# Cross attention in fp32 on 32-row strips, two groups' outputs turned together on chip, and one written-out order from the self attention to the router

## The chip, the cores and the metric

The kernel runs on one core of a Trainium2 chip. The metric is the device time of one execution in microseconds (us), lower is better. TensorE (PE) multiplies, VectorE (DVE), ScalarE (ACT) and GpSimd (POOL) do the rest, and SyncE (SP) issues most DMAs. PE writes to PSUM, which has eight banks of 128 partitions by 512 fp32 columns.

## The reference

A decoder layer after the post-norm pattern, x of shape (2, 1024, 256), context of shape (2, 77, 256), 16 heads of 16 channels:

```python
x = _layernorm(x + _L0_attn_ref(x, ...))                  # causal self attention, gated queries
x = _layernorm(x + _L0_xattn_ref(x, ctx_1024, ctx_1024, mask, ...))
x = _layernorm(x + _L0_ffn_ref(x, ...))                   # shared SwiGLU + 2 of 16 routed experts
# _L0_xattn_ref:
qm, km, vm = _split_heads(q @ Wq.T + bq), _split_heads(k @ Wk.T + bk), _split_heads(v @ Wv.T + bv)
scores = jnp.einsum('bnlh,bnph->bnlp', qm, km) / sqrt(16); scores = jnp.where(mask, scores, -1e8)
out = einsum('bnlp,bnph->bnlh', softmax(scores), vm)      # then @ Wo.T + bo
```

The router picks the two highest of 16 scores, so everything before it is kept near fp32 precision.

## The kernel before

Each engine has one program in an order written out by hand; semaphores join them. Heads go in groups of four: 8 *pairs* (batch b, group g), NN = 8. Tokens go in 4 chunks of 512 (0 and 1 are batch 0).

**Front.** Projections of chunks 0 to 3 (PE L1019, L1030). Queries and keys are split into three bf16 parts, written to DRAM and read back as *stacks* of 96 rows (six copies of 16 channels), so that one bf16 matmul has nearly fp32 precision. The context's keys are split and stacked too (`split_context` L1242, `stack_context` L440).

**Self attention**, 12 steps a pair (`attention` L896, `step` L936). Per step: scores of four heads (L918, bf16, PSUM banks 2 to 5), exponentials of two heads at a time (ACT L754), and the values of two steps before (L931: fp32, four heads side by side in 32 columns each, banks 6 and 7). Between them PE makes *units* for the next pair (L866, L871), scores whose maxima DVE takes (L1305), in banks 0 and 1 by turns. An output is turned by DVE (`take_output` L1371, L1373), scaled by POOL (L614), turned back (`give_output` L1378), stored to DRAM (L418) and read back transposed to features (`load_output` L427). PE, DVE, ACT and POOL loop twice over three pairs (L985, L1420); pairs 0 and 7 stand outside. Pair 7 has no units; in its steps 0 to 7 one tile each of the output projection of batch 0 runs (`out_tile` L883, L885) with `add_tile` L1339 and `moments` L1325.

**Between the attentions.** normalise L1437, `turn` (PE transposes L1001, copied by ACT L772), cross query projection (L1060), bias (L1291), the same bf16 parts through DRAM into stacks for all pairs at once, the projections of chunks 2 and 3 (L885), then all cross units (L1081: 256 bf16 matmuls of 77 columns) with their maxima (L1463), turned and split into three bf16 rows.

**Cross attention**, the same `attention` with two steps a pair (chunks c = 0 and 1 of 512 queries), 77 keys, three pairs per loop turn; outputs again by DRAM. **After it** output projection, norm 2, `turn` and router logits (L1100). Then the shared FFN begins (first matmul L1124 at 535.90 us): two chunks, 47 expert tiles, two chunks, final norm.

## Time and profile before

| | us |
|---|---|
| median of 3 runs | 868.32 |
| lowest and highest | 867.36, 869.92 |
| the profiled execution | 870.15 |
| its span in the profile | 868.2 |
| PE busy | 748.6 (86%) |
| DVE busy | 488.8 (56%) |
| ACT busy | 297.8 (34%) |
| POOL busy | 182.8 (21%) |
| mean granted PE clock | 0.932 of 2.4 GHz |

An fp32 matmul is two records in the trace, and a record's time holds the end of its pipeline; what follows can start earlier. So the pace of matmuls is read from the start of one group to the start of the next, not from mean durations. "issue" is time in which an engine waits for nothing that the profile shows. Times are from the start of the span.

### The profile page before, as it was taken

What the parts mean: (1) busy time and instruction counts of PE and PEld (TensorE: products, weight loads), DVE (VectorE), ACT (ScalarE), POOL (GpSimd) and SP (SyncE); (2) the same over time, 40 slices, a digit from 0 to 9 for tenths busy, and PEclk for the clock granted to TensorE, in tenths of its full rate; (3) what the DMA queues carried; (4) which work ended last, traced back from release to release, by engine and by line L of the source; (5) the groups of instructions that cost most, each with busy time, mean ns of one, the idle gap of its engine ahead of it and who ended that gap; (6) DMA issues with size and microseconds to landing.
All of it is one profiled execution on the core that took longest, in us unless ns stands there. A gap on an engine that the chain in (4) does not pass through costs nothing.

```text
span 868.2 us, 12711 instructions
## 1 busy us (share of the span) xinstructions
PE 748.6 (86%) x3690; PEld 383.6 (44%) x3691; DVE 488.8 (56%) x1000; ACT 297.8 (34%) x462; POOL 182.8 (21%) x214
## 2 busy tenths in 40 slices
PE   5987688989789898958548979899999999989995
PEld 2643233333233332425323266465556666655563
DVE  2668687887778875457545676421134333332556
ACT  1531245546455456634106903011122222211221
POOL 4422021121211211232501200471000000017500
PEclk8998699999899999979657987999999999999998
DMA  9356323223122311126741369931022222213301
GB/s 263 122 172 197 80 86 116 82 62 123 63 85 80 103 50 63 62 70 160 185 96 42 137 204 349 348 107 42 1 71 87 85 89 86 85 63 106 103 24 49
DMA packets 66256, 95.45 MB, mean 110 GB/s; under 512 B 10932, under 2 KB 52737, under 8 KB 63876
## 3 DMA queue, kind: packets, MB, share of 16 engines
q1 hardware_dynamic: 58365, 82.72, 30.4%
q0 software_dynamic: 3072, 8.39, 3.0%
q10 hardware_dynamic: 4776, 3.82, 1.7%
q8 instruction: 20, 0.33, 0.2%
q14 instruction: 23, 0.19, 0.1%
HBM read 57.70 MB, written 36.81 MB: 109 GB/s over the span
## 4 chain that ended last, share of the span: by engine, by line
PE 68%; DVE 15%; DMA 6%; issue 6%; ACT 2%; SPq 1%; POOL 1%; DVEq 0%; PEld 0%; ACTq 0%; POOLq 0%; PEldq 0%
PE PS L1124 12%; PE PS L931 9%; PE PS L1166 9%; DVE tops L1305 8%; PE PS L866 6%; PE PS L1134 6%; PE PS L918 5%; PE PS L1185 5%; PE PS L885 3%; PE PS L1019 2%; DMA region_r<-xq_parts_d 2%; DMA xq_parts_d<-region_m 2%; DVE region_s L1371 1%; PE PS L1156 1%; PE PS L871 1%
## 5 line engine op out<-in xcount | busy, mean ns | idle before, releaser
L754 ACT ACTIVATE region_r<-PS 128x1024 f32<-128x1024 f32 (+3 forms) x224 | 176.2, 839 | 136.3 <-PE PS L918 135.5
L1305 DVE TENSOR_REDUCE tops<-PS 128x1 f32<-128x512 f32 (+3 forms) x304 | 188.5, 655 | 51.4 <-PE PS L871 29.8
L866 PE MATMUL PS<-region_r 96*128 96x512 bf16 (+3 forms) x384 | 118.0, 344 | 38.0 <-DVE tops L1305 31.6
L1124 PE MATMUL PS<-feat_b,region_s 128*128 128x512 f32 (+1 forms) x256 | 117.6, 605 | 0.8 <-DVE region_m L1631 0.8
L931 PE MATMUL PS<-region_r 128*32 128x512 f32 (+3 forms) x896 | 99.5, 518 | 0.4 <-ACT region_r L754 0.4
L918 PE MATMUL PS<-region_r 128*128 128x512 bf16 (+3 forms) x384 | 89.8, 331 | 5.4 <-DMA region_r<-region_r 4.5
L866 PEld LDWEIGHTS PS<-region_r 96*128 96x128 bf16 x384 | 33.5, 98 | 136.7 <-DVE tops L1305 121.7
L1166 PE MATMUL PS<-region_r,region_m 128*128 x188 | 88.7, 594 | 0.4 <-ACT region_m L816 0.4
L624 POOL TENSOR_SCALAR_AFFINE_SELECT region_r<-region_r 128x512 f32<-128x512 f32 x64 | 40.6, 635 | 207.0 <-ACT region_r L754 207.0
L1579 DVE TENSOR_TENSOR region_w<-region_m,PS 128x512 f32<-128x512 f32 x32 | 21.9, 687 | 99.8 <-PE PS L1124 99.8
L1124 PEld LDWEIGHTS PS<-feat_b,region_s 128*128 128x128 f32 x256 | 49.8, 195 | 51.8 <-issue 50.2
L693 POOL DMA_INDIRECT region_r<-slots_y_d,slots_u x32 | 30.6, 956 | 196.3 <-DMA slots_y_d<-region_m 186.8
L1622 DVE TENSOR_TENSOR region_m<-region_m,PS 128x256 f32<-128x256 f32 x47 | 19.8, 421 | 88.1 <-ACT region_m L822 88.1
L806 ACT ACTIVATE region_m<-PS 128x512 f32<-128x512 f32 x32 | 19.1, 597 | 145.2 <-PE PS L1124 145.2
L1134 PE MATMUL PS<-region_s,region_w 128*128 128x256 f32 x256 | 61.5, 387 | 2.8 <-issue 2.8
L1134 PEld LDWEIGHTS PS<-region_s,region_w 128*128 128x128 f32 x256 | 49.5, 194 | 22.1 <-issue 16.5
L1185 PE MATMUL PS<-region_r,region_m 128*128 x188 | 48.4, 380 | 1.5 <-DVE region_m L1626 1.5
L918 PEld LDWEIGHTS PS<-region_r 128*128 128x128 bf16 x384 | 32.4, 98 | 36.4 <-issue 11.3
L1185 PEld LDWEIGHTS PS<-region_r,region_m 128*128 128x128 f32 x188 | 35.6, 190 | 25.9 <-issue 23.4
L871 PE MATMUL PS<-causal_s,idb 128*128 128x128 bf16 (+2 forms) x176 | 44.7, 254 | 0.0
L595 POOL TENSOR_TENSOR region_m<-region_m 128x512 bf16<-128x512 f32 x24 | 28.4, 1196 | 76.8 <-ACT region_m L727 76.8
L1166 PEld LDWEIGHTS PS<-region_r,region_m 128*128 128x128 f32 x188 | 32.0, 190 | 23.4 <-issue 23.4
(142 smaller groups left out, 838.4 us busy)
## 6 DMA issues: line engine op xcount, KB each, us to landing
region_r<-in_rw_dram SPq DMA_DIRECT2D x12, 1024.0 KB, 12.4
region_r<-q_parts_d SPq DMA_DIRECT2D x48, 128.0 KB, 2.6
region_r<-k_parts_d SPq DMA_DIRECT2D x48, 128.0 KB, 2.7
slots_x_d<-region_m SPq DMA_DIRECT2D x8, 768.0 KB, 3.5
region_r<-xq_parts_d SPq DMA_DIRECT2D x12, 512.0 KB, 9.2
region_m<-slots_x_d SPq DMA_DIRECT2D x47, 128.0 KB, 2.0
slots_y_d<-region_m SPq DMA_DIRECT2D x47, 128.0 KB, 1.7
o_self_d<-region_s SPq DMA_DIRECT2D x16, 256.0 KB, 2.0
```

The costliest lines, as they stand in the source:

```text
L624: pool.affine_select(out=blk, in_=blk, pattern=[[0, GH], [1, P]], compare_op=ALU.is_ge, fill=zero, base=0, channel_multiplier=-1).then_inc ...
L693: pool.indirect_dma_start(out=gathered[:, t, k, :], out_offset=None, in_=slots_y_d, in_offset=bass.IndirectOffsetOnAxis(ap=slots_u[:, k, t ...
L754: act.activation(probs[0:A.keys, st % A.slots, 2 * hp:2 * hp + 2, q0:CH], PS[0:A.keys, 2 + 2 * hp:4 + 2 * hp, q0:CH], ACT.Exp, scale=SCALE ...
L866: mm = pe.matmul(bank[:, a * w:(a + 1) * w], q_st[0:A.max_rows, p, h0 + a, i * P:(i + 1) * P], k_st[0:A.max_rows, p, h0 + a, kc * CH:kc * ...
L871: mm = pe.matmul(out_, idb[:], causal_s[:, 0:nh, :], start=False, stop=True, skip_group_check=True)
L918: mm = pe.matmul(PS[0:A.keys, 2 + h, q0:CH], keys, queries, start=True, stop=True)
L931: mm = pe.matmul(PS[32 * h:32 * h + 32, 6 + c, q0:CH], v_st[:, p, j, h, :], weights[:, st % A.slots, h, q0:CH], start=(j == 0), stop=(st = ...
L1124: mm = pe.matmul(PS[:, 2 * (h % 2) + w, :], ws[:, k, h * P:(h + 1) * P], feat_b[:, k, bass.ds(n * CH, CH)], start=(k == 0), stop=(k == KD ...
L1134: mm = pe.matmul(PS[:, 4 + u, 0:D], hidT[:, (h - 1) % 4, u * P:(u + 1) * P], sw3_s[:, h - 1, :], start=(h == 1), stop=(h == hs))
L1166: mm = pe.matmul(PS[:, 2 + p, :], xs_T[:, p, k * P:(k + 1) * P], w, start=(k == 0), stop=(k == KD - 1))
L1185: mm = pe.matmul(PS[:, 6 + p, 0:D], xs_hT[:, p, k * P:(k + 1) * P], w, start=(k == 0), stop=(k == KD - 1))
L1305: v.tensor_reduce(tops[:, h0:h0 + nh, i, kc], PS[:, bank0 + k % 2, 0:nh * w].rearrange("p (a w) -> p a w", a=nh), AX.X, ALU.max).then_inc( ...
```

## The change

**Cross keys and queries.** No bf16 parts, no stacks, no DRAM. Weight columns are permuted so that a projected 128-row tile holds two groups: a strip of 32 rows for each head index, with 16 rows of group a = 0 and 16 of a = 1. `take_queries` writes the tile twice, each time with the other group's rows set to 0 by a per-row factor (ACT for tile m = 0, DVE for m = 1). `xk_all` has the keys of head h only in strip h (POOL, 16 small operations before the self attention); the strip's free rows carry the mask's fill and, by a small DMA, the negated maxima (`store_cross_tops`). A cross unit is one fp32 matmul of 128 rows by 128 queries over 4 x 77 = 308 columns; there are 64, each with one DVE reduce of 308 columns. Cross scores are four fp32 matmuls of 32 rows each, strip h into bank 2 + h; a step's scores wait for both exponentials of the step before.

**Outputs.** The value stack puts group a in columns 16a to 16a+15 of a head's 32, `scale_output` writes both groups' blocks into `o_both`, and `give_output` turns it once for two groups straight into `feat_a`. The DRAM tensors `o_self_d`, `o_cross_d`, `xq_parts_d`, `xk_parts_d` and their DMAs are gone.

**Order.** Loops over pairs are written out on all engines. Into pair 7 come: two projection tiles of batch 0 in each of steps 0 to 3, norm 1 at steps 5 and 6, `turn` at 7 and 8, cross query projection at 9 and 10, tiles 8 and 9 at 11. Then the units of cross pairs 0 and 1 and tiles 10 to 15; then 16 cross steps, with the units of pair x+2, the turns and projections of chunks 2 and 3 (steps 2 to 4), projection tiles of batch 0 (steps 9 to 12), norm 2 (13, 14). Everything that is neither scores nor values uses banks 0 and 1 in one common order (`banks_in_order`). The shared FFN's weights are loaded when the self attention's last scores are done.

The core of the diff:

```diff
-            def store_output(A, s, dst_d, n, c):
-                sync.wait_ge(s.o_ready, CPB * (n + 1) + (c + 1))
-                sync.sem_inc(sync_turn, 1)
-                dst = dst_d[bass.ds(n, 1), :, c * CH:(c + 1) * CH].rearrange("o r t -> (o r) t")
-                sync.dma_start(dst, o_nrm[:, c, :]).then_inc(s.o_stored[c], 16)
...
+            def store_cross_tops(x):
+                sync.wait_ge(*out_of_bank("tops", x))
+                b, m, a = pair_of(x)
+                for h in range(GH):
+                    row = 32 * h + HD * (1 - a)
+                    dst = xq[b][row:row + 1, a, m, :].rearrange("o (i t) -> o i t", t=P)
+                    src = xtops_T[QT * h:QT * (h + 1), x % 2:x % 2 + 1, :]
+                    sync.dma_start(dst, src).then_inc(xtop_in, 16)
...
+            sync.wait_ge(scores_ready, 2 * STEPS)
             for dst, src in ((sw1_s, sw1), (sw2_s, sw2)):
                 sync.dma_start(dst, src.rearrange("(k p) n -> p k n", p=P)).then_inc(shared_w_in, 16)
+            store_cross_tops(0)
             sync.dma_start(sw3_s, sw3.rearrange("(k p) n -> p k n", p=P)).then_inc(shared_w_in, 16)
+            for x in range(1, NN):
+                store_cross_tops(x)
...
+            for n in range(NN):
+                for st, (_, _, q0) in enumerate(SELF.steps):
+                    exponentials(SELF.ns * n + st, P, q0)
+                    if n == NN - 1 and st == 5:
+                        norm(n1, 0)
+                        norm(n1, 1)
+                    if n == NN - 1 and st in (7, 8):
+                        take_turned("turn1", st - 7)
+                    if n == NN - 1 and st in (9, 10):
+                        take_queries(st - 9, 0)
+            for e in range(CPB * NN):
+                exponentials(STEPS + e, SKV, 0)
+                if e == 1:
                     norm(n1, 2)
                     norm(n1, 3)
+                if e in (2, 3):
+                    take_turned("turn1", e)
+                if e in (3, 4):
+                    take_queries(e - 1, 0)
+                if e == 13:
+                    norm(n2, 0)
+                    norm(n2, 1)
+            take_turned("turn2", 0)
+            take_turned("turn2", 1)
+            norm(n2, 2)
+            norm(n2, 3)
+            take_turned("turn2", 2)
+            take_turned("turn2", 3)
...
+            def free_bank(*name):
+                k = BANK_USE[name]
+                if k < 2:
+                    pe.wait_ge(unit_taken, (SELF.nu + 1) * NN)
+                else:
+                    pe.wait_ge(bank_taken[k % 2], k // 2)
+                return k % 2, bank_filled[k % 2]
...
+            def cross_units(x, tiles):
+                b, m, a = pair_of(x)
+                for i in tiles:
+                    if i % TPC == 0:
+                        pe.wait_ge(*out_of_bank("xq", CPB * b + i // TPC, m))
+                    bank, filled = free_bank("unit", x, i)
+                    pe.matmul(PS[:, bank, 0:GH * SKV], xq[b][:, a, m, i * P:(i + 1) * P], xk_all[:, x, :],
+                              start=True, stop=True).then_inc(filled, 1)
...
+            def cross_scores(e):
+                x, c = divmod(e, CPB)
+                b, m, a = pair_of(x)
+                pe.wait_ge(xtop_in, 16 * GH * (x + 1))
+                pe.wait_ge(exp_done, 2 * (STEPS + e))
+                for h in range(GH):
+                    mm = pe.matmul(PS[0:SKV, 2 + h, :], xk_all[32 * h:32 * h + 32, x, h * SKV:(h + 1) * SKV],
+                                   xq[b][32 * h:32 * h + 32, a, m, c * CH:(c + 1) * CH], start=True, stop=True)
+                    if h % 2:
+                        mm.then_inc(scores_ready, 1)
...
+                    if n == NN - 1:
+                        if st == 0:
+                            pe.wait_ge(small_in, SMALL)
+                        if st < TPC:
+                            if st % 2 == 0:
+                                pe.wait_ge(o_ready, final_of(3, st // 2) + 1)
+                            out_tile("add1", 2 * st)
+                            out_tile("add1", 2 * st + 1)
+                        if st in (7, 8):
+                            turn(n1, "turn1", st - 7)
+                        if st in (9, 10):
+                            project_queries(st - 9)
+                        if st == 11:
+                            pe.wait_ge(o_ready, final_of(7, 0) + 1)
+                            out_tile("add1", 8)
+                            out_tile("add1", 9)
...
+            pe.wait_ge(xk_step, 2 * GH * B)
+            values_of(NN - 1, SELF.ns - 2)
+            cross_units(0, range(TPC))
+            values_of(NN - 1, SELF.ns - 1)
+            cross_units(0, range(TPC, QT))
+            out_tile("add1", 10)
+            out_tile("add1", 11)
+            turn_cross_tops(0)
+            cross_units(1, range(QT))
+            pe.wait_ge(o_ready, final_of(7, 1) + 1)
+            for t in range(12, 16):
+                out_tile("add1", t)
+            for e in range(CPB * NN):
+                x, c = divmod(e, CPB)
+                cross_scores(e)
+                if c == 0 and x + 1 < NN:
+                    turn_cross_tops(x + 1)
+                if e == 3:
+                    turn(n1, "turn1", 3)
+                if e == 4:
+                    project_queries(3)
+                if x + 2 < NN:
+                    cross_units(x + 2, range(TPC * c, TPC * c + 2))
+                if e:
+                    cross_values(e - 1)
+                if x + 2 < NN:
+                    cross_units(x + 2, range(TPC * c + 2, TPC * c + 4))
+                if e == 2:
+                    turn(n1, "turn1", 2)
+                if e == 3:
+                    project_queries(2)
+                if 9 <= e < 13:
+                    if e % 2:
+                        pe.wait_ge(o_ready, OUTPUTS // 2 + final_of(3, e // 2 - 4) + 1)
+                    out_tile("add2", 2 * (e - 9))
+                    out_tile("add2", 2 * (e - 9) + 1)
+                if e == 15:
+                    turn(n2, "turn2", 0)
+            cross_values(CPB * NN - 1)
+            turn(n2, "turn2", 1)
...
+            for c in range(CPB):
+                pe.wait_ge(o_ready, OUTPUTS // 2 + final_of(7, c) + 1)
+                for t in range(TPC * (CPB + c), TPC * (CPB + c + 1)):
+                    out_tile("add2", t)
+            pe.wait_ge(o_taken, CPB + 2 * OUTPUTS)
+            router_logits(0)
+            router_logits(1)
+            turn(n2, "turn2", 2)
+            router_logits(2)
+            turn(n2, "turn2", 3)
+            router_logits(3).then_inc(logits_ready, 1)
...
+            def give_output(o):
+                n, c = divmod(o, CPB)
+                b, m, a = pair_of(n % NN)
+                if a:
+                    v.wait_ge(o_scaled, o + 1)
+                    v.transpose(feat_a[:, m, b * S + c * CH:b * S + (c + 1) * CH], o_both[:, c, :]).then_inc(o_ready, 1)
...
+            take_cross_units(0, range(TPC))
+            take_output(OUTPUTS - 1)
+            take_cross_units(0, range(TPC, QT))
+            add_two(n1, "add1", 10)
+            aggregate(n1, 2)
+            give_output(OUTPUTS - 1)
+            take_cross_tops(0)
+            take_cross_units(1, range(QT))
+            add_two(n1, "add1", 12)
+            add_two(n1, "add1", 14)
+            aggregate(n1, 3)
+            for e in range(CPB * NN):
+                x, c = divmod(e, CPB)
+                if c == 0 and x + 1 < NN:
+                    take_cross_tops(x + 1)
+                if e == 4:
+                    take_queries(3, 1)
+                if x + 2 < NN:
+                    take_cross_units(x + 2, range(TPC * c, TPC * c + 2))
+                if e:
+                    take_output(OUTPUTS + e - 1)
+                if x + 2 < NN:
+                    take_cross_units(x + 2, range(TPC * c + 2, TPC * c + 4))
+                if e == 2:
+                    normalise(n1, 2)
+                    normalise(n1, 3)
+                if e == 3:
+                    take_queries(2, 1)
+                if 9 <= e < 13:
+                    v.wait_ge(bias_added, 1 + (e - 9) // 2)
+                    add_two(n2, "add2", 2 * (e - 9))
+                if e in (10, 12):
+                    aggregate(n2, e // 2 - 5)
+                if e == 14:
+                    normalise(n2, 0)
+                    normalise(n2, 1)
+                if e:
+                    give_output(OUTPUTS + e - 1)
+            take_output(2 * OUTPUTS - 1)
+            v.wait_ge(bias_added, NCH)
+            add_two(n2, "add2", 8)
+            give_output(2 * OUTPUTS - 1)
+            add_two(n2, "add2", 10)
+            aggregate(n2, 2)
+            add_two(n2, "add2", 12)
+            add_two(n2, "add2", 14)
+            aggregate(n2, 3)
+            normalise(n2, 2)
+            normalise(n2, 3)
```

## Rows read from the trace of the kernel before

**Rows 1.** Windows of core 0; stretch, then each engine's busy us, clock, DMA

```profile
374.00:386.00 12.00, 3.76 (x15) 2.86 (x16) 9.93 (x13) 1.56 (x3) 7.67 (x3) 0.65 0.36 118
386.00:421.00 35.00, 25.02 (x83) 14.14 (x81) 19.36 (x49) 11.65 (x22) 6.82 (x6) 0.94 0.64 160
421.00:461.00 40.00, 22.53 (x257) 16.88 (x257) 25.93 (x37) 1.52 (x3) 10.44 (x8) 0.50 0.44 102
461.00:499.00 38.00, 35.64 (x193) 9.01 (x193) 21.91 (x44) 34.19 (x35) 9.83 (x20) 0.93 0.29 101
499.00:536.00 37.00, 30.19 (x165) 26.48 (x161) 23.13 (x80) 7.05 (x14) 1.24 (x2) 0.84 0.82 264
```

**Rows 2.** Chain that ended last, self attention: start us, us, what

```profile
194.34 0.86 PE PS L918 x4
...
228.58 0.86 PE PS L918 x4
...
231.42 2.88 issue
...
267.90 0.86 PE PS L918 x4
```

**Rows 3.** Timeline of POOL and DVE in the self attention: start us, us, instruction

```profile
102.00 0.63 POOL L624 TENSOR_SCALAR_AFFINE_SELECT region_r<-region_r 128x512 f32<-128x512 f32 x1 [23.97 <-ACT region_r L754]
...
184.25 0.70 DVE L1378 STREAM_TRANSPOSE region_s<-region_s 128x512 f32<-128x512 f32 x1
```

**Rows 4.** Timeline of PE in self pair 7

```profile
344.47 1.12 PE L918 MATMUL PS<-region_r 128*128 128x512 bf16 x4
...
347.80 1.06 PE L931 MATMUL PS<-region_r 128*32 128x512 f32 x8
...
348.80 1.13 PE L885 MATMUL PS<-region_w,feat_a 128*128 128x256 f32 x4
...
370.69 2.78 PE L931 MATMUL PS<-region_r 128*32 128x512 f32 x24
```

**Rows 5.** Timeline of PE between the attentions

```profile
398.51 3.69 PE L885 MATMUL PS<-region_w,feat_a 128*128 128x256 f32 x16 [1.04 <-DVE rows L1339]
...
404.52 3.70 PE L1060 MATMUL PS<-feat_b,region_w 128*128 128x512 f32 x8 [0.74 <-ACT feat_b L772]
...
408.06 1.04 PE L1001 MATMUL PS<-idf,rows 128*128 128x128 f32 x8
```

**Rows 6.** Groups by form: line engine op tiles xcount | busy us, mean ns

```profile
L1305 DVE TENSOR_REDUCE tops<-PS 128x1 f32<-128x384 f32 x64 | 34.2, 553 | 9.9 <-PE PS L871 8.4
L1371 DVE STREAM_TRANSPOSE region_s<-PS 128x512 f32<-128x512 f32 x32 | 22.7, 711 | 20.4 <-PE PS L931 20.2
L614 POOL TENSOR_TENSOR region_s<-region_s 128x256 f32<-128x256 f32 x32 | 19.8, 620 | 71.0 <-DVE region_s L1373 71.0
L1339 DVE TENSOR_TENSOR rows<-PS,rows 128x256 f32<-128x256 f32 x32 | 12.1, 418 | 17.4 <-PE PS L885 17.4
L772 ACT ACTIVATE feat_b<-PS 128x512 f32<-128x512 f32 x16 | 9.0, 591 | 17.9 <-PE PS L1001 17.8
L766 ACT ACT_TABLE_LOAD x5 | 6.4, 1283 | 0.1
L1291 DVE TENSOR_SCALAR region_m<-PS,bq_s 128x512 f32<-128x512 f32 x8 | 5.9, 748 | 6.9 <-issue 4.2 <-PE PS L1060 2.7
```

**Rows 7.** Timeline of PE in the cross attention

```profile
471.09 1.09 PE L918 MATMUL PS<-region_r,region_s 128*77 x4
...
472.11 1.06 PE L931 MATMUL PS<-region_r 128*32 128x512 f32 x8
```

**Rows 8.** Timeline of PE ahead of the shared FFN

```profile
518.93 1.85 PE L1100 MATMUL PS<-router_s,feat_b 128*128 128x16 f32 x16
...
535.90 6.37 PE L1124 MATMUL PS<-feat_b,region_s 128*128 128x512 f32 x8
```

**Rows 9.** Page, part 6: the small DMAs of the self maxima, us to landing

```profile
region_r<-region_r SPq DMA_DIRECT2D x24, 8.0 KB, 1.9
```

1047 lines of the change are left out of this document (449 added, 598 removed).

## The prediction

> **What bounds the kernel now.** I read the windows of each stage first, then the chain of waits, then the timeline at the joints between stages. The shared FFN starts at 535.90 [rows 8] and its 332 us to the end have no changed line that matters, so the question is when that matmul starts. Behind the last self values lie five stretches [rows 1]: 12 us with PE busy for 3.8 (an output through DRAM, normalise, pads), 35 us of projections and parts with 25.0, 40 us of cross units with 22.5 at a granted clock of 0.50, the cross attention, 38 us with ACT busy for 34.2, and 37 us up to the router. The units are paced by DVE's reduces and by transfers, the cross attention by ACT. Inside the self attention PE and DVE pass two banks to and fro; a pair takes 228.58 - 194.34 = 34.24 us [rows 2].
>
> **Up to pair 7.** Two gains. The loop's jump back is on the chain with 2.88 us of issue, and PE runs slower behind it: that pair took 267.90 - 228.58 = 39.32 against 34.24 [rows 2]. Written out, the jump and its 5.1 us go; the first three pairs of the loop body are straight code of the same length as what is added and run without such a stall, so I take 0 for fetching more code. `give_output` is halved; one of a pair's two runs between unit reduces that the chain passes through [rows 3], the other while PE turns maxima. Four even pairs by 0.63 are 2.5 us. The removed DMAs and the context's stacks were hidden: nothing on the chain waits for them. POOL's 16 new operations on 308 columns, by L614's 0.62 us for 256 columns [rows 6] about 0.75 us each, need 12 us; POOL idles 23.97 us there [rows 3], cover for twice the price; at three times it the mask of pair 0's first step would come some 12 us late. Sum: pair 7's first scores at 344.47 - 7.6 = 336.9 [rows 4].
>
> **Pair 7 (A).** Before, its twelve steps take 27.1 us, from 344.47 to 371.6, which lies inside the values of 370.69 (24 records, three groups, the last two behind the steps) [rows 4]. PE sets them: scores 0.9, values 1.0 (347.80 to 348.80), a tile 0.9 (16 records in 3.69). The eight tiles are only shifted to steps 0 to 3: those four cost 13.3, then step 4 costs 2.1. At step 5 ACT swaps to the square root and back: two table loads of 1.28 and two small operations of 0.3 [rows 6] stand before the exponentials of step 6. PE has only 0.95 + 1.6 us of work there and waits 2.4; the norm has to be ready for step 7's turn, which then starts at once. Steps 7 and 8 get a turn each, 8 transposes in 1.04; steps 9 and 10 a query projection each, 8 records in 3.44 (3.70 with the last one's tail); step 11 two tiles, 1.8 [rows 5]. Walked from step 5's start: its exponentials end at 1.2, the norm at 3.1, the table is back at 4.4, the exponentials of step 6 end at 5.5; step 7's scores can start between its two halves, at 4.95; values and turn to 7.7; step 8 with its turn to 10.35; steps 9 and 10 (scores 0.9, values 0.8 to 1.0, projection 3.44) to 15.6 and 20.95; step 11 to 24.7. ACT's copies (0.59 each, two for each turned or projected half) fit between its exponentials. A = 13.3 + 2.1 + 24.7 = 40.1.
>
> **Units of pairs 0 and 1, tiles 10 to 15 (B).** The trace has no matmul of 308 fp32 columns. Bounds for one: 0.43 us, that of 256 (two records, half of a tile), and 0.86, that of 512 (a quarter of 3.44) [rows 5]; passes scale with columns, so 0.52. Its reduce: between 0.42 (L1339, 256 columns) and 0.55 (L1305, 384) [rows 6]; I take 0.48. With two banks, fill, drain, reduce and release make 1.25 us for two, so 0.62 to 0.65 a unit. Values 2.0, eight units around the last output (take 0.71, reciprocal 0.25 on DVE between them) 5.2, tiles 10 and 11 1.8, then 3.4 of waiting, since DVE has two adds, two statistics, an aggregate, a turn and the maxima before it frees the second bank; seven more units 4.5, four tiles 3.6. B = 20.5. The maxima's row needs four small DMAs, 1.9 us to landing each [rows 9], and has 8 us. On SP's queue the shared weights now stand ahead of it: two loads of 1 MB before pair 0's maxima (some 12 us, in which they must land), one before pair 1's (9 us). If they don't, PE waits for the difference, once or twice; from pair 2 on nothing is in the way, and the maxima of pair x+1 have two steps, 8.7 us.
>
> **Cross steps (C).** The main unknown is the four score matmuls on 32 rows each; no row has such strips. Lower bound: four value matmuls, side by side in columns, start 1.00 us ahead of the next group (347.80, 348.80) [rows 4]. Upper bound: four fp32 matmuls of 512 columns one after another, 3.44 [rows 5]. I take 1.0, as the column strips of the same width are the nearest kind. The Trainium skill (TensorE: Matmul & The Clock Gate, Part 3) reports 3.07 times for four row tiles of 512 columns, not 4; by it the scores would take 3.44 / 3.07 = 1.12, 2 us more in all, an estimate. A step to 11 is then scores 1.0, four units 2.05, values 1.0, and 0.3 for the weight load that each change between strips and the full array exposes (scores and values start 1.02 apart, values and what follows 1.00, not 0.86 [rows 4, 7]): 4.35. ACT needs 2 x 0.98 (34.19 us for 35 instructions [rows 1]), DVE 4 x 0.48 + 0.71 + 0.25 + half of 0.70 = 3.2; both are hidden, so ACT is no longer the bound. Against this speaks a rule of the Trainium skill (TensorEngine Tiling (Array Packing), Key Properties): a change of tiling mode drains the engine. A step has four changes; if each cost 0.23, by which the 1.09 of four score records outlast their 0.86 [rows 7], instead of the 0.14 seen, that is 4 x 16 x 0.09 = 6 us more, an estimate.
>
> Exceptions: step 2 waits for normalise and turns, 7.85. Step 3 has a turn, then units whose banks ACT frees only after its exponentials (1.5 us of waiting), then a projection of 3.44 behind DVE's reduces: 11.25. Step 4 again 3.44, and a bank that DVE frees after two operations of 0.75 [rows 6]: 9.65. Steps 9 to 11 have two tiles each (1.8), and DVE, with two adds and two statistics more, frees a bank 0.5 us late: 6.65. From step 12 no units cover the chain scores, both exponentials, next scores: 1.0 + 0.2 + 2.0 = 3.3 a step; step 12 with two tiles 4.5; step 14 pays ACT's table swap and waits, 5.2; step 15 to its values 4.3. C = 8.7 + 7.85 + 11.25 + 9.65 + 17.4 + 20.0 + 4.5 + 3.3 + 5.2 + 4.3 = 92.2.
>
> **To the router (D).** Turn 1.05 and eight tiles by 0.9; tile 12 waits for the last output (0.2 + 0.71 + 0.25 + 0.1 + 0.62 + 0.1 + 0.70, and two adds that stand ahead on DVE), so the tiles end at 9.45; logits of two chunks by 1.85 [rows 8] to 13.15, normalise of chunks 2 and 3 beside it; turn, copies, logits twice 7.75. The last part is turn 1.05, one copy with its wait 0.9 to 1.0, logits 1.85, twice. D = 21.0 against 37 [rows 1], since all but the last chunk's output is there already.
>
> **The sum.** 336.9 + 40.1 + 20.5 + 92.2 + 21.0 = 510.7 for the first shared matmul, 25.2 us ahead of 535.90. The profiled execution took 870.15, 1.8 over the median of the runs shown; it becomes 845.0, and against the median 868.3 - 25.2 = 843.1. 17.6 of the 25.2 come from behind 344.47: 191.4 become 173.8. Less than the idle of the old stretches promises, because 64 fp32 units take 33 us of PE where 256 bf16 ones had 22.5, and the cross steps become PE-bound.
>
> **Rivals.** *Strips run one after another.* For: no row shows row strips, and they would need four banks written at once. Against: column strips overlap fully. Price 2.44 a step, in 16 steps 39, less some 3 where PE waits for DVE anyway: 879, slower. It turns at 25.2 / 16 = 1.6 us more than 1.0, so at 2.6 us for a step's four scores. *The common order of two banks binds.* Some 110 fills share banks 0 and 1, with DVE or ACT in strict order behind; if each costs 0.15 us more than my walk has, 17 us: 860. For: the self units already show DVE and PE alternating. Against: in steps to 11 DVE has 1.1 us to spare. *The waits are covered,* because DVE and ACT reach them earlier than I walk. If the waits in pair 7 (2.4), in B (3.4) and in steps 2 to 4 (some 7) are half as long, and the bank waits of D vanish, it is 12 to 18 us less: 828; the first shared matmuls, 6.37 for what takes 3.43 at the full clock, could give 3 more. *Clock.* Should units and strips leave PE at half clock as the old units did [rows 1], B and C lose tens of us. Their matmuls are four times as long, so I hold it unlikely.
>
> **How the numbers follow.** Forecast 0.60 (833 to 853), serial strips 0.13, banks 0.12, covered waits 0.12, clock 0.03. The range 822 to 864 holds the forecast and most of banks and covered waits, some 0.8; it leaves out serial strips and clock. Under 0.3% this kernel's runs can't be told from no change. Faster: 0.60 + 0.12 + three quarters of banks, 0.81. Same 0.03. Slower 0.16.
>
> **What would show it.** A self pair of 34 us with no 39 one, and pair 7's first scores at 337. Pair 7 40 us, with PE idle about 2.4 after step 5 for ACT. Eight score records of 32 rows starting 1.0 us ahead of what follows; 3.4 there would be serial strips. Steps 5 to 8 at 4.35, the last at 3.3 with ACT closing the wait. First L1124-like matmul at 511. If PE's idle is spread over many short waits for DVE's reduces, the banks bind. It is wrong if the clock falls under 0.9 in B or C.

## The result, and the profile after

| | before | changed |
|---|---|---|
| median | 869.12 us (4 runs) | 857.65 us (4 runs) |
| lowest, highest | 867.36, 870.08 | 853.22, 860.42 |
| ratio, 95% interval | | 0.9854, 0.9817 to 0.9891 |
| profiled execution, span | 870.15, 868.2 | 853.22, 851.3 |

The change gains 11.5 us by the medians, 1.1 to 1.8% by the interval; I had forecast 25.2 us. The profiled execution is the quickest of the four, two others took 860.2 and 860.4. What they differ in comes out with e6, below.

The same stages as in [rows 1] and [rows 4], cut at the joints of the changed kernel (windows; stretch, length, busy us of PE, PEld, DVE, ACT and POOL, granted clock, DMA share, GB/s): pair 7, units and tiles, cross steps, turns and router, routing.

```profile
337.85:377.61 39.76, 36.77 (x217) 17.63 (x217) 16.25 (x44) 26.30 (x37) 10.96 (x12) 1.00 0.05 12
377.61:398.07 20.46, 18.32 (x75) 9.92 (x74) 14.00 (x36) 0.00 (x0) 0.62 (x1) 1.00 0.36 134
398.07:494.03 95.96, 86.16 (x433) 34.67 (x432) 58.50 (x147) 43.11 (x50) 13.90 (x17) 0.96 0.01 2
494.03:518.47 24.44, 22.08 (x125) 19.63 (x121) 11.62 (x41) 5.35 (x9) 0.62 (x1) 0.78 0.80 256
518.47:536.19 17.72, 12.93 (x21) 5.63 (x22) 12.63 (x29) 4.14 (x5) 0.43 (x1) 0.73 1.10 348
```

PE is busy for 86.2 of the cross steps' 96.0, ACT for 43.1 only: the bound has moved to PE, as forecast. The old half-clock stretch of 40 us [rows 1] is gone. But the last two lines, the turns with the router and the routing, stand at 0.78 and 0.73.

| stretch | forecast | measured |
|---|---|---|
| pair 7's first scores | 336.9 | 337.85 |
| pair 7 (A) | 40.1 | 39.76 |
| units of pairs 0, 1 and tiles (B) | 20.5 | 20.46 |
| cross steps (C) | 92.2 | 95.96 |
| to the first shared matmul (D) | 21.0 | 24.44 |
| first shared matmul | 510.7 | 518.47 |
| from there to the shared expert's first down-projection (551.40 - 535.90 before) | 15.5, as before | 17.72 |

The chain that ended last shows the pace of the self pairs, with four pairs between these two pieces:

```profile
148.68 2.38 DVE tops L1270 x4
...
284.39 2.38 DVE tops L1270 x4
```

The timeline of the changed kernel where C goes wrong and behind it (start, duration, instruction; what ended the idle time before it stands in brackets):

```profile
398.07 1.10 PE L919 MATMUL PS<-region_m,region_r 32*77 32x512 f32 x8
399.10 0.33 PE L911 MATMUL PS<-idf,region_r 128*128 128x128 f32 x1
...
481.61 1.28 ACT L697 ACT_TABLE_LOAD   x1
...
481.73 1.10 PE L919 MATMUL PS<-region_r 32*77 32x512 f32 x8 [1.17 <-ACT region_r L691]
...
483.40 1.28 ACT L691 ACT_TABLE_LOAD   x1
...
486.77 1.81 PE L919 MATMUL PS<-region_r 32*77 32x512 f32 x8 [2.94 <-ACT region_r L691]
...
488.51 1.94 PE L929 MATMUL PS<-region_r 77*32 77x512 f32 x8
...
490.38 1.97 PE L885 MATMUL PS<-idf,rows 128*128 128x128 f32 x8
...
506.83 1.33 PE L885 MATMUL PS<-idf,rows 128*128 128x128 f32 x8
508.93 3.56 PE L1057 MATMUL PS<-router_s,feat_b 128*128 128x16 f32 x16 [0.78 <-ACT feat_b L703]
512.33 1.95 PE L885 MATMUL PS<-idf,rows 128*128 128x128 f32 x8
515.06 3.57 PE L1057 MATMUL PS<-router_s,feat_b 128*128 128x16 f32 x16 [0.78 <-ACT feat_b L703]
...
518.71 1.28 ACT L746 ACT_TABLE_LOAD   x1 [3.79 <-PE PS L1057]
```

The first step's scores on strips start at 398.07 and what follows at 399.10: 1.03. In step 14 PE waits 2.94 for ACT, which swaps tables for norm 2's square root and back. Behind that step 15's four scores last 1.81 instead of 1.10, its values 1.94 instead of 1.06, its turn 1.97 instead of 1.09: the lower clock. The last two groups of logits, of 16 columns, take 3.56 and 3.57 where [rows 8] has 1.85. And the sigmoid's table is loaded at 518.71, behind the last logits, which end as the first shared matmul starts at 518.47. In the kernel before, one group of logits was at half too, and the table was loaded beside it, 3.5 us ahead of its end:

```profile
532.44 1.28 ACT L800 ACT_TABLE_LOAD   x1
...
532.47 3.59 PE L1100 MATMUL PS<-router_s,feat_b 128*128 128x16 f32 x16 [0.69 <-ACT feat_b L772]
```

### The profile page after: what moved, and what is told of

Read it like the earlier page. It is cut to its first block, busy times and chain, and to the rows that moved or that the text cites. A ratio compares the mean times of both kernels' runs of the same rounds, so it can differ in the third digit from the quotient of the medians.

```text
span 851.3 us, 11382 instructions
## 1 busy us (share of the span) xinstructions
PE 763.2 (90%) x3606; PEld 383.3 (45%) x3633; DVE 474.1 (56%) x1008; ACT 296.0 (35%) x456; POOL 179.2 (21%) x212
## 4 chain that ended last, share of the span: by engine, by line
PE 73%; DVE 17%; issue 4%; ACT 3%; DMA 2%; SPq 1%; POOL 0%; another core or an unknown queue 0%; DVEq 0%; ACTq 0%
PE PS L1093 13%; PE PS L1135 10%; DVE tops L1270 9%; PE PS L856 8%; PE PS L812 6%; PE PS L1103 6%; PE PS L1154 5%; PE PS L904 3%; PE PS L874 3%; PE PS L842 3%; PE PS L947 2%; PE PS L929 2%; PE PS L919 2%; PE PS L894 2%; DVE region_r L1350 2%
## 5 line engine op out<-in xcount | busy, mean ns | idle before, releaser
L1093 PE MATMUL PS<-feat_b,region_r 128*128 128x512 f32 (+1 forms) x256 | 118.6, 609 | 0.8 <-DVE region_m L1616 0.8
L842 PE MATMUL PS<-region_r 128*128 128x512 bf16 (+3 forms) x361 | 83.8, 325 | 8.8 <-DMA region_r<-region_r 4.4
L856 PE MATMUL PS<-region_r 128*32 128x512 f32 (+3 forms) x768 | 81.8, 498 | 0.0
L1093 PEld LDWEIGHTS PS<-feat_b,region_r 128*128 128x128 f32 x256 | 50.1, 196 | 52.3 <-issue 50.8
L1103 PE MATMUL PS<-region_r,region_w 128*128 128x256 f32 x256 | 59.9, 379 | 2.0 <-issue 2.0
L1103 PEld LDWEIGHTS PS<-region_r,region_w 128*128 128x128 f32 x256 | 48.6, 190 | 20.9 <-issue 15.7
L561 POOL TENSOR_TENSOR region_r<-region_r 128x256 f32<-128x256 f32 x32 | 19.8, 620 | 141.6 <-DVE region_r L1353 141.6
L817 PE MATMUL PS<-causal_s,idb 128*128 128x128 bf16 (+2 forms) x173 | 43.1, 249 | 0.0
```

Of the source, the lines that this page charges most:

```text
L817: mm = pe.matmul(out_, idb[:], causal_s[:, 0:nh, :], start=False, stop=True, skip_group_check=True)
L842: mm = pe.matmul(PS[:, 2 + h, q0:CH], k_st[:, n % RING, h, j * P:(j + 1) * P], q_st[:, n % RING, h, c * CH + q0:(c + 1) * CH], start=True, ...
L856: mm = pe.matmul(PS[32 * h:32 * h + 32, 6 + c, q0:CH], v_st[:, n % 2, j, h, :], probs[:, st % SELF.slots, h, q0:CH], start=(j == 0), stop= ...
L1093: mm = pe.matmul(PS[:, 2 * (h % 2) + w, :], ws[:, k, h * P:(h + 1) * P], feat_b[:, k, bass.ds(n * CH, CH)], start=(k == 0), stop=(k == KD ...
L1103: mm = pe.matmul(PS[:, 4 + u, 0:D], hidT[:, (h - 1) % 4, u * P:(u + 1) * P], sw3_s[:, h - 1, :], start=(h == 1), stop=(h == hs))
```

## The experiments

e1 and e3 to e8 change one thing each in the changed kernel, e2 adds to e1, and e9 to e15 build on e3. A *filler* is a spare matmul that nobody reads. Steps and stretches are read from each run's own timeline of PE, from the start of one group to the start of another.

**e1: fillers in the waits of steps 13 and 14.**

```diff
+ def fill_wait(count):
+     for u in range(2):
+         pe.wait_ge(*out_of_bank("add2", 6 + u))
+     for u in range(count):
+         pe.matmul(PS[:, u % 2, :], wxo_s[:, 0, 0:P], feat_a[:, 0, 0:CH], start=True, stop=True)
...
+                if e in (13, 14):
+                    fill_wait(1 if e == 13 else 3)
```

> Adds one spare 512-column fp32 matmul behind the values matmuls of cross step 13 and three behind those of step 14 (0.9 us each at full clock), into the two banks that stand free there, where TensorE waits 1.17 and 2.94 us for ScalarE's exponentials and table loads. Nothing reads them. My theory is that TensorE's clock falls to half because it waits there: then step 15 (scores 1.81, values 1.94, turn 1.97 in the changed kernel) runs at full clock (1.1, 1.1, 1.1), step 15 takes about 4.7 instead of 7.26 us, and the profiled time falls by 2 to 3 us to about 850.5 to 851.5; if the low clock of the router's logits (3.6 us for 16 matmuls) comes from the same waits, by 3 more. Rival: the level is set by something other than what TensorE does in those waits; then step 15 stays near 7.3 us, the fillers at half clock cost up to 2 us where they outlast the waits, and the time is 853 to 855. If the 5 to 7 us between the quicker and the slower executions of the changed kernel come from those same waits, they shrink; if not, they stay.

Median 854.72 (853.60 to 856.31). Timeline of PE in e1, steps 14 and 15:

```profile
488.54 2.84 PE L938 MATMUL PS<-feat_a,region_w 128*128 128x512 f32 x6
491.55 1.10 PE L919 MATMUL PS<-region_r 32*77 32x512 f32 x8 [0.17 <-ACT region_r L691]
492.58 1.06 PE L929 MATMUL PS<-region_r 77*32 77x512 f32 x8
493.58 1.09 PE L885 MATMUL PS<-idf,rows 128*128 128x128 f32 x8
...
495.71 1.09 PE L885 MATMUL PS<-idf,rows 128*128 128x128 f32 x8
```

Step 14 is 5.04 long as in the changed kernel, the fillers lie in its wait. Step 15, with its values, takes 495.71 - 491.55 = 4.16 instead of 7.26, at full clock. So the low clock of step 15 comes from PE's idle in steps 13 and 14, and costs 3.1 us here. e2, with the same fillers, repeats the 4.16; the profiles of e5, e6, e7 and e8, with the waits as they were, have step 15's first values at 1.92 to 1.94, as the changed kernel. In e4, whose wider scores leave waits of 0.21 and 0.74 only, they take 1.07 with no filler at all. From 495.71 to the first shared matmul (520.11) it is 24.40, the changed kernel's 24.44: the tail's low clock is another matter. This profiled execution was 4.8 us late at step 0 already (402.86), so its total of 854.83 missed the 850.5 to 851.5 that I expected, and tells less than the step does. The four executions span 2.7 us instead of 7.2.

**e2: fillers in the tail too.** The same matmul into bank 2 between the logits of chunks 0 and 1, behind those of chunk 1, and behind each of the last two turns.

> The fillers of the run before and four more of the same size in the tail: one each between the logits of chunks 0 and 1, behind those of chunk 1, behind the turn of chunk 2 and behind the turn of chunk 3 (the last two stand where TensorE waits 0.8 us for ScalarE's copy; the first two cost 0.9 us each unless a wait covers them). If the long run of 32 matmuls of 16 columns and the waits for the copies let the clock fall, the logits of chunks 2 and 3 go from 3.56 to about 1.85 us for 16 and the turn of chunk 3 from 1.95 to 1.05: minus 4.3 us for at most 2 us of filler, so 2 to 4 us below the first run, and first shared matmul near 512 to 514 instead of 518.5. If the clock has another cause there, the logits stay at 3.6 and the run is 1 to 3 us slower than the first.

Median 855.43. The last two logits groups fall to 1.93, the last turn to 1.07. But the two fillers among the logits took 1.10 and 2.05 and stood in no wait, and behind the second the turn of chunk 2 took 1.64, so the clock fell there for a while all the same. It is 23.55 from the same point to the first shared matmul, against e1's 24.40, where I had expected 2 to 4 us less. The last logits can run at full clock; the price was nearly the gain.

**e3: batch 0's second block ahead.**

```diff
+EARLY_ADDS = {8: (0,), 9: (1, 2), 10: (3,)}
+EARLY_TURNS = {13: 0, 14: 1}
...
-                if e == 13:
+                if e == 10:
                     norm(n2, 0)
                     norm(n2, 1)
...
-                if e == 14:
+                if e == 12:
                     normalise(n2, 0)
                     normalise(n2, 1)
```

> Batch 0's second block one step or two ahead: output tiles in cross steps 8, 9 (four) and 10 instead of 9 to 12, ScalarE's two square roots behind the exponentials of step 10 instead of 13, VectorE's normalising in step 12 instead of 14, the two turns in steps 13 and 14 instead of in step 15 and behind it. Steps 9 to 11 take 6.8 us on TensorE and ScalarE works 1.9 of them, so the table swap (1.28 twice and 0.5) lies under TensorE there. Theory that the stall for the swap and the clock that follows are what step 14, step 15 and part of the tail cost too much: step 14 falls from 5.04 to about 3.3, step 15 from 7.26 to about 3.5 (its turn of 2 us gone, values at full clock), one turn of 1.1 leaves the tail: 5 to 8 us less, 845 to 848 in the profile. Rival, that the length of steps 12 to 15 is set by the two passes of exponentials with no room beside them: then only the swap's 1.7 comes back, 851. Other side: the four tiles in step 9 hold up the order of the two banks and the gain is given back in steps 8 to 10: 853 and above.

Median 851.35 (850.36 to 853.34), 6.3 below the changed kernel's, though the profiled 851.00 misses the 845 to 848 that I expected. ACT and PE in e3:

```profile
469.05 1.28 ACT L701 ACT_TABLE_LOAD   x1
...
474.82 1.28 ACT L695 ACT_TABLE_LOAD   x1
476.11 1.93 ACT L695 ACTIVATE region_r<-PS 77x1024 f32<-77x1024 f32 x2
...
481.44 1.10 PE L923 MATMUL PS<-region_r 32*77 32x512 f32 x8 [0.90 <-ACT region_r L695]
...
487.97 1.10 PE L923 MATMUL PS<-region_r 32*77 32x512 f32 x8
```

Steps 12 to 14 take 3.25, 3.27 and 3.26, with the turns in them, at full clock. Steps 8 and 9 got longer by 2.3 and 1.7 for the tiles they took over, so up to step 15's scores nothing is gained: 88.57 from step 0, against 88.70. From there to the first tile of chunk 2 it is 4.66 (487.97 to 492.63) instead of 8.69, since the two turns are gone from there and what is left runs at full clock. Together, from the first cross score to that tile, it is 93.23 instead of 97.39. So 4.2 of the 6.3 us are seen in this stage; the other 2.1 no stage shows, and executions differ by more. The swap (at 469 and 474.8, with ACT waiting 3.9 us for DVE between) stands beside PE's units and costs PE 0.82 in front of step 12.

**e4: scores on whole operands instead of strips.**

```diff
-  mm = pe.matmul(PS[0:SKV, 2 + h, :], xk_all[32 * h:32 * h + 32, x, h * SKV:(h + 1) * SKV],
-                 xq[b][32 * h:32 * h + 32, a, m, c * CH:(c + 1) * CH], start=True, stop=True)
+  mm = pe.matmul(PS[0:SKV, 2 + h, :], xk_all[:, x, h * SKV:(h + 1) * SKV],
+                 xq[b][:, a, m, c * CH:(c + 1) * CH], start=True, stop=True)
```

> The four scores matmuls of a cross step read all 128 rows of keys and queries instead of a strip of 32 each (the rows outside a head's strip are zero in the keys' block, so the sum is the same). In the changed kernel four strips take 1.03 us from the first score to what stands behind; at the price of four whole 512-column matmuls (3.44 us bound in the prediction, or 3.6 by the shared expert's 0.9 each) a step gets 2.4 us longer where TensorE is the bound: 16 x 2.4 = 38 us, 890. If instead the exponentials (1.93 us a step) or the two banks' order set the length of the twelve steps with units, part is covered: in steps 5 to 8 and 12 to 15 the cycle of scores and exponentials takes the matmuls' time in full, so no less than 8 x 2.4 = 19 us, 872, is expected in any case. If strips run no quicker than whole operands, the time stays at 853 to 858.

Median 884.50, ratio to before 1.0181 (1.0162 to 1.0199). PE in e4, step 0:

```profile
398.88 3.60 PE L919 MATMUL PS<-region_m,region_r 128*77 128x512 f32 x8
402.32 0.27 PE L911 MATMUL PS<-idf,region_r 128*128 128x128 f32 x1
```

3.44 for what the strips do in 1.03: the upper bound of the prediction, to the digit. From step 0 to step 15 it is 117.78 instead of 88.70, 29 us. Steps 5 to 11 lose 2.2 each, steps 3 and 4 1.4 and 1.6, and step 14 only 0.3, where ACT's table swap covers it. Without the strips the change would be a loss of 1.8%.

**e5: the wait for the zeroed slots away from the sigmoid.**

```diff
             take_turned("turn2", 1)
+            act.wait_ge(zeroed, 16 * NN)
             norm(n2, 2)
...
-            act.wait_ge(zeroed, 16 * NN)
             act.wait_ge(logits_ready, 1)
```

> ScalarE's wait for the zeroed slots stands ahead of the square roots of chunks 2 and 3 instead of directly ahead of the wait for the logits. In the changed kernel the sigmoid's table load (1.28 us) starts at 518.71, 0.24 us behind the last logits, and the sigmoid ends 1.9 us behind them; in the kernel before, with no other wait ahead of that for the logits, it was loaded at 532.44, 3.5 us ahead of them. Theory: a table load goes in front of the function but behind a wait that stands by itself; then the load moves under the logits, the sigmoid starts 1.3 us earlier and first down-projection of the shared expert with it: 1.3 us less, 852 in the profile if the front is the same. Rival: the place of the load has another cause, or the routing chain is not what TensorE waits for: time within 0.3 us of the changed kernel's and the load still behind the logits.

Median 854.36 (851.99 to 860.33). ACT in e5:

```profile
523.30 1.28 ACT L746 ACT_TABLE_LOAD   x1
...
527.03 0.38 ACT L746 ACTIVATE region_m<-PS 128x256 f32<-128x256 f32 x1 [2.45 <-PE PS L1057]
```

The load lies 3.5 us ahead of the last logits' end (526.83) again, as in the kernel before, and from first shared matmul to first down-projection it takes 543.26 - 526.83 = 16.43 instead of 17.72: 1.3, as expected. The total can't show it, since the executions differ by 8 us.

**e6: the exponential's table ahead of pair 0.** One exponential of a single column behind the issue of the rows' load.

> One exponential of a single column, behind ScalarE's issue of the rows' load and ahead of pair 0. In the changed kernel the exponential's table load starts at 99.59, 1.1 us behind the first scores, and the first exponential at 100.89, 2.4 us behind them; in the kernel before it was loaded at 91.44 and the first exponential starts 1.05 us behind the scores. The profiled executions of the changed kernel and of the first runs differ by up to 5 us in the stretch from pair 0's scores (98.5, 97.8, 99.8) to pair 7's first output tile (339.9, 343.1, 345.0), and there alone; the granted clock of 80 to 120 us is 0.74 in the quicker and 0.62 in the slower ones. Theory: the late table load leaves TensorE idle in pair 0's first steps, and whether its clock then stays at half for some more steps is what the executions differ in; with the load early the spread of 7 us (853.2 to 860.4) shrinks to under 2 and the median falls by 2 to 4 us. Rival: the clock of pair 0 falls for the 4.4 us wait for the transfer of the top rows, which stays: then nothing but at most 0.4 us is gained and the spread stays.

Median 858.40 (855.05 to 861.90). The load moved to 78.78 and the first exponential came 1.14 us behind the scores (2.41 in the changed kernel), but nothing was gained and the spread is as wide. My theory of the spread is refuted. What the executions do differ in shows in windows of pair 0 (the third number from the right is the granted clock), of the changed kernel first:

```profile
100.00:104.00 4.00, 3.27 (x19) 1.50 (x17) 2.97 (x6) 2.82 (x3) 0.63 (x1) 0.84 0.69 215
104.00:108.00 4.00, 3.40 (x23) 1.13 (x24) 3.98 (x8) 2.17 (x4) 1.05 (x2) 1.00 0.79 279
108.00:112.00 4.00, 3.52 (x29) 1.23 (x29) 3.28 (x7) 1.09 (x2) 1.41 (x3) 1.00 0.05 18
```

and of e1, whose code is the same up to there:

```profile
100.00:104.00 4.00, 3.80 (x18) 1.68 (x17) 2.98 (x6) 2.15 (x3) 0.63 (x1) 0.50 0.73 203
104.00:108.00 4.00, 3.88 (x16) 1.63 (x15) 3.06 (x5) 1.54 (x4) 0.63 (x1) 0.50 0.71 266
108.00:112.00 4.00, 3.64 (x13) 0.59 (x12) 1.98 (x3) 0.74 (x1) 0.63 (x1) 0.50 0.00 0
```

PE is busy in nearly all of e1's windows and stays at half. The clock comes back at about 101 us in the one and at about 113 in the other. From pair 0's first scores to pair 7's first tile the profiles give 241.4 to 241.9 us where it is back by about 104, 242.9 to 243.0 where between 105 and 109 (e7 apart), and 245.1 to 245.2 where between 113 and 115: 3.8 us. Behind step 14 there is a second such place: from step 15's scores to the first shared matmul it is 31.7 in the changed kernel, 29.7 in e6, 33.6 in e5, 34.1 in e8, a range of 4.4, while all of them have step 14's wait of 2.9. The two together span more than the 7.2 us between the changed kernel's own executions.

**e7: every output turned again.** `give_output` runs for even pairs too, from the unscaled block, and its result is written over later.

> Every output is turned again (the even pairs' too, from the unscaled block, and written over by the odd pair's later): 14 transposes of 0.69 us more on VectorE, 8 in the self pairs and 6 to 8 in the cross steps. My prediction put 2.5 us on halving them, all in the self pairs, where VectorE's reduces of the units come last; the cross steps were to hide theirs beside TensorE. So 2.5 us more than the changed kernel, 856 to 860. If they were hidden in the self pairs too the time is the same; if each counts in full, 8 x 0.69 = 5.5 more.

Median 858.81. Its pair 0 got its clock back at about 108 us, as e8's did, so these two compare: from first scores to pair 7's first tile (PE, e7, then e8)

```profile
98.67 1.04 PE L842 MATMUL PS<-region_r 128*128 128x512 bf16 x2 [4.38 <-DMA region_r<-region_r]
...
343.52 1.99 PE L874 MATMUL PS<-region_w,feat_a 128*128 128x256 f32 x8
```

```profile
99.34 1.03 PE L843 MATMUL PS<-region_r 128*128 128x512 bf16 x2 [4.39 <-DMA region_r<-region_r]
...
342.32 1.99 PE L875 MATMUL PS<-region_w,feat_a 128*128 128x256 f32 x8
```

244.85 against 242.98: halving the turns is worth 1.9 us there, and 0.3 in steps 0 to 11 (76.47 against the changed kernel's 76.19). I had 2.5 for the first and nothing for the second.

**e8: a shorter reduce of the cross units** (80 columns of 308 are read, so the maxima are of part of the keys).

> VectorE's reduce of a cross unit reads 80 columns instead of 308 (the maxima are then of part of the keys, so the outputs move in their last digits only as long as exp does not overflow): about 0.25 us instead of 0.49, 64 times. If the order of the two shared banks sets the pitch of the units (0.68 us measured, where TensorE's matmul takes 0.62 and the cycle is matmul, reduce, matmul into the same bank), the pitch falls to about 0.62 and the eight-unit runs of batch 0 by some 0.5 us each; in the steps with units 48 x 0.06 = 3 us at most. If TensorE's own time is the bound there, nothing changes: within 0.5 us of the changed kernel. If VectorE is what steps 3 and 4 (11.2 and 10.0 us) wait for, these two get shorter by 1 us.

Median 855.76. The reduce falls from 465 to 230 ns. The stretch of the first 16 units gets 1.4 us shorter (18.04 against 19.47 from the first unit to step 0), steps 0 to 11 1.5 together, 0.24 in those that have it. Steps 1 and 4 to 8 don't move. So halving the reduce frees 2.9 us in all. What the two banks would cost with no reduce at all this run can't say, but in six of the twelve steps DVE's reduce is not what PE waits for.

**e9: chunk 0's logits between the tiles of chunks 2 and 3** (on e3, the kernel with batch 0's block ahead).

```diff
                     out_tile("add2", t)
-            pe.wait_ge(o_taken, CPB + 2 * OUTPUTS)
-            router_logits(0)
-            router_logits(1)
+                pe.wait_ge(o_taken, CPB + 2 * OUTPUTS)
+                router_logits(c)
```

> On top of the run with batch 0's second block ahead (e3): the router's logits of chunk 0 stand between the output tiles of chunks 2 and 3, those of chunk 1 behind them, as in the kernel before, where runs of 16 matmuls of 16 columns alternated with tiles and kept 1.85 us until the last two. In e3 the 32 in one run take 3.64 us at full clock and everything behind them is at half (logits 3.57, turn 1.95, logits 3.57). Theory: the unbroken run of small matmuls ahead of the waits for the copies is what lets the clock fall in the tail; apart, the logits of chunk 2 go back to 1.85 and the turn of chunk 3 to 1.05: 1.7 to 4.3 us less than e3 between the first of these tiles and the first shared matmul (22.84 us in e3), less up to 1.2 us that chunk 3's norm comes later: 19.5 to 21.5. Rival: the waits for ScalarE's copies (0.8 us each) and the turns do it, whatever stands ahead: 22.5 to 24.

Median 852.63. From the first of these tiles to the first shared matmul 517.43 - 493.80 = 23.63, where e3 has 22.84; I had expected 19.5 to 21.5. The turn and the logits of chunk 2 take 1.90 and 3.57, at half. So the clock is low there without an unbroken run of 32.

**e10: the last two turns together** (on e3).

```diff
             turn(n2, "turn2", 2)
+            turn(n2, "turn2", 3)
             router_logits(2)
-            turn(n2, "turn2", 3)
```

> On top of e3: the turn of chunk 3 directly behind that of chunk 2, then the logits of chunks 2 and 3, so that one of the two waits for copies is covered by logits. In e3: turn 504.03, logits 505.93, turn 509.34, logits 512.06, shared 515.47. With the same half clock behind the first turn: turn, 1.9, turn 1.95, logits 3.57 with the copies beside them, logits 3.57: 0.8 us less than e3. If the shorter waits keep the clock up as well, up to 4 us less.

Median 851.28, the same as e3. The stretch is 21.17 instead of 22.84, so 1.7 were gained there in the profiles: two waits, 0.83 and 0.78 in e3, became one of 0.25, where I had counted one. The medians don't show it. The turn of chunk 3 is at half (1.97) with only that wait of 0.25 us ahead of it: covering the waits did not keep the clock.

**e11: fillers ahead of pair 0** (on e3): eight bf16 matmuls in the 4.4 us wait for the top rows.

> On top of e3: eight bf16 matmuls of 512 columns (0.43 us each at half clock) between the turn of pair 0's tops and pair 0's first scores, in the 4.4 us for which TensorE waits for the top rows' transfer; nothing reads them. In the profiled executions so far the clock is at half from about 80 us and comes back between 101 and 114 us, with nothing else different, and the time from pair 0's first scores to pair 7's first tile goes with it (241.4 us in the changed kernel's profile, 245.2 in e1 and e2, 243.0 in e3 and e4). Theory: it is this wait that keeps the clock down into pair 0; with the fillers pair 0 runs at full clock in every execution, the stretch is 241.0 to 241.5, the executions lie within 1 us of each other, and the median falls 1.5 to 2 us below e3 (851.35). Rival: the fillers at half clock are not what brings the level back, then spread and median are those of e3 (850.4 to 853.3).

Median 852.14 (850.70 to 854.94). Refuted: the eight took 3.6 us at half clock, the clock is still at half when pair 0 begins, and the spread stays. Why it comes back at times up to 14 us apart I leave open.

**e12: e3, e5 and e10 together.**

> The three changes of order together: batch 0's second block ahead (e3), ScalarE's wait for the zeroed slots ahead of the last square roots (e5), the last two turns together (e10). If they add up, e3's median 851.35 less 1.3 for the sigmoid's table and 0.8 for the covered wait: 849.2, range 847.5 to 851. If the routing chain's 1.3 us and the turns' 0.8 hide each other (both end in the same sigmoid, one behind the other, so they should not), 850.

Median 849.26 (847.48 to 849.67), where I had expected 849.2. In its profile the clock held until about 514, so the last turn took 1.15 and the logits of chunks 2 and 3, in one group, 4.28 where e10 has 6.85. The order of PE's work there is e10's: when the clock falls differs too. And from first shared matmul to first down-projection it is 15.50, which is 2.2 below the changed kernel's, where e5's reordering explains 1.3: here the clock was full behind PE's wait for DVE, without any filler. The expected sum held neither of these, so that the median met it is in part luck.

**e13: fillers in the tail's two waits alone** (on e3; each is one fp32 matmul of 512 columns, as in e2).

```diff
             turn(n2, "turn2", 2)
+            fill_tail()
             router_logits(2)
             turn(n2, "turn2", 3)
+            fill_tail()
```

> On top of e3: one spare 512-column fp32 matmul behind the turn of chunk 2 and one behind the turn of chunk 3, 0.9 us each at full clock, where TensorE waits 0.83 and 0.78 us for ScalarE's copy; none between the logits. In e3 both logits groups behind are at half (3.57 us each). In e2 four fillers, two of them among the logits, brought both to 1.93. If the two waits are what lets the clock fall in the tail, the logits of chunks 2 and 3 fall to 1.85 to 1.95 and the stretch from the first of these tiles to the first shared matmul (22.84 us in e3) to about 19.5. If the small matmuls and the turns themselves are, the fillers alone don't hold it: the clock falls in or behind the turn of chunk 2 as before, the fillers take 1.8 to 2 us at half, and the stretch is 23.5 to 25.

Median 849.33 (848.90 to 849.85), 2.0 below e3. PE in e13:

```profile
505.64 1.07 PE L889 MATMUL PS<-idf,rows 128*128 128x128 f32 x8
506.55 1.02 PE L1065 MATMUL PS<-feat_a,region_w 128*128 128x512 f32 x2
507.54 1.93 PE L1060 MATMUL PS<-router_s,feat_b 128*128 128x16 f32 x16
509.32 1.07 PE L889 MATMUL PS<-idf,rows 128*128 128x128 f32 x8
510.23 1.02 PE L1065 MATMUL PS<-feat_a,region_w 128*128 128x512 f32 x2
511.23 1.93 PE L1060 MATMUL PS<-router_s,feat_b 128*128 128x16 f32 x16
513.00 3.68 PE L1102 MATMUL PS<-feat_b,region_r 128*128 128x512 f32 x8
```

The stretch is 18.75 instead of 22.84: 4.1 us for two matmuls that nobody reads. The medians differ by 2.0 only; in e13's profile the tiles start 1.6 us later than in e3's, and the routing behind is 0.7 longer (17.75 against 17.05). With the fillers in the waits everything in this stretch runs at full clock. In e10, where turns and logits stood in the waits instead, it did not, so the waits alone may not be the cause; with e12 against e10 in mind, one profile of each can't settle what is.

**e14: e13 and e5 together; e15: four fillers while DVE chooses the experts.**

```diff
                 pe.wait_ge(scores_done, 1)
+                for u in range(4):
+                    pe.matmul(PS[:, 4 + u % 2, :], sw1_s[:, 0, 0:P], feat_b[:, 0, 0:CH], start=True, stop=True)
                 pe.wait_ge(counted, 1)
```

> The last run (e13: batch 0's second block ahead, a spare matmul in each of the two waits for copies) with ScalarE's wait for the zeroed slots ahead of the last square roots (as e5). e5's table load moved ahead of the logits and took 1.3 us out of the routing chain. If that adds, the median is 849.33 less 1.3: 848.0, range 847.3 to 848.8, and from the first shared matmul to the first down-projection 16.4 instead of 17.75. If the routing chain has slack on TensorE's side, it stays at 849.3.

> The run before with four spare 512-column fp32 matmuls between the first half of chunk 0's hidden products and the count of tokens, where TensorE waits 4 to 6 us for VectorE's choice of experts and comes back at half clock (counts 1.19 and 1.06, the next eight products 4.4 to 5.1 instead of 3.6 in the changed kernel and most runs). If the wait is the cause, the counts take 0.67 and 0.60 and the eight products 3.60: first shared matmul to first down-projection 14.5 to 15.3 instead of 16.4, median 846.3 to 847. If the four (3.7 us) outlast the wait, as much is lost as gained: 848.

e14: median 847.99, where I had expected 848.0, but its six runs lie between 842.9 and 852.0, and the time alone tells nothing; the routing stretch is 16.41, against 17.75 in e13. e15: median 845.65 (845.51 to 852.19, five of six under 847.5), ratio to before 0.9743 (0.9716 to 0.9770). PE in e15:

```profile
518.14 3.60 PE L1087 MATMUL PS<-feat_b,region_r 128*128 128x512 f32 x8
522.69 0.70 PE L1090 MATMUL PS<-region_m,before_s 128*128 128x256 f32 x2 [0.95 <-DVE region_m L1525]
523.22 0.59 PE L1091 MATMUL PS<-region_m,ones_s 128*128 128x256 f32 x2
523.65 3.60 PE L1104 MATMUL PS<-feat_b,region_r 128*128 128x512 f32 x8
530.05 1.97 PE L1114 MATMUL PS<-region_r,region_w 128*128 128x256 f32 x8 [2.80 <-issue]
```

The counts of tokens (L1090, L1091) take 0.70 and 0.59 at full clock, and from the first shared matmul (514.62) to 530.05 it is 15.43, the forecast's 15.5 (for this run I had expected 14.5 to 15.3). So of the routing stretch's miss 1.3 was the table load and 1.0 the clock behind PE's wait for DVE. That second part is the pattern of an execution too: e12 has 15.50 there without the four fillers. e15 beats both kernels.

## Why the prediction was wrong

The sign and the new bound came as forecast, but the gain was 11.5 instead of 25.2 us. The mechanism that failed is the same in three places: I priced PE's waits as idle time only, and took the work behind them at full clock. The median lies inside my range and close to the 860 of the rival *banks*, but not by that rival's cause; that is luck. Point by point:

- **Up to pair 7.** The pairs now take 33.9 us (four from 148.68 to 284.39 on the chain), none 39: the jump's cost went, as forecast. Missed by 0.95. The halved `give_output`, sized at 2.5, measured 1.9 (e7), and pair 0's first scores start 0.44 later than before (98.48 against 98.04).
- **A and B.** Missed by 0.3 and 0.0. In B two errors cancel: the first eight units took 5.49 instead of 5.2 and the last seven 4.75 instead of 4.5 (0.68 each), and the stretch from the end of tile 11 to those seven, sized at 3.4 of waiting, took 2.79. The reduce was 0.47 (0.48 in the forecast).
- **Strips.** 1.03 against 1.0; *serial strips* is out. e4 prices the rival at 29 us where I had 36, since PE's waits for ACT and DVE cover more of it. Steps 5 to 8 took 4.58 on average where the forecast had 4.35; in two of the four 0.17 is the turn of the next maxima (441.00 to 441.16), which the sum of a step left out. The Trainium skill's figure for four row tiles (TensorE: Matmul & The Clock Gate, Part 3) is 3.07, which gave 1.12, an estimate; here the ratio is 3.44 / 1.03 = 3.3, and the measured one decides. The Trainium skill's rule that a mode change drains the engine (TensorEngine Tiling (Array Packing), Key Properties) would have made steps 5 to 8 4.71 long, an estimate. Part of that may be in the 4.58, but no run prices the drain by itself.
- **Common order of two banks.** Not what failed: C without step 15 missed by 0.8 us only, and halving the reduce frees 2.9 (e8). *Covered waits*: not seen; steps 2 to 4 came at 7.55, 11.17 and 10.03 against 7.85, 11.25 and 9.65. This rival's price of 12 to 18 us doesn't come out of its terms either: half of 2.4, 3.4 and 7 is 6.4, and D by its own figures has some 3.2 of waiting.
- **The step that failed in C** is "step 15 to its values 4.3". I took the full clock. It took 7.26, which is 3.0 of the 3.8 us that C missed by, and e1 gives 4.16 with the waits ahead of it filled. I had the wait itself ("step 14 pays ACT's table swap and waits, 5.2", measured 5.04), and did not follow what it does to PE's clock. The rival *Clock* asked for half clock in all of B and C, and I gave it 0.03; that it would fall at single places was no rival of mine, and my sign for it, a clock under 0.9 in B or C, does not catch it: they stand at 1.00 and 0.96.
- **The step that failed in D** is "turn 1.05, one copy with its wait 0.9 to 1.0, logits 1.85, twice". The last turn took 1.95 and both logits groups 3.56 and 3.57. From start to start this part took 518.47 - 506.83 = 11.64 instead of 7.75, so 3.9 too long, and what stands ahead of it 12.80 instead of 13.15: with rounding, the 3.4 that D missed by. [Rows 8] showed such logits at 1.85, but a group at half clock (532.47, above) stood close behind in that trace. e13 brings this part back to 7.36 with fillers alone (505.64 to 513.00). What lets the clock fall there stays open.
- **"No changed line that matters" behind 535.90.** A wait was added in front of the sigmoid, and its table load went behind the logits: 1.3 us (e5). With the clock, 1.0 (e15), the routing stretch was 2.2 longer. Behind it the rest took 315.1, 1.7 less than before; 1.6 of that is the first down-projection, which was at half before (3.38 from its start to the next group's, now 1.80).
- **The sum.** 0.95 - 0.3 + 0.0 + 3.8 + 3.4 + 2.2 - 1.7 = 8.3, and the profiled 853.22 stands 8.2 over the forecast's 845.0. The median is a further 4.4 above the profiled execution, and I had subtracted 1.8 for it, so some 6 of the 14.6 us between 857.65 and my 843.1 come from this step alone. I treated the clock's pattern as a property of the code. It differs from one execution to the next, in pair 0 and behind step 14 (e6).

What was not tried: leaving batch 0's blocks behind the last pair, and the price of unrolling by itself.
